# A transformer's last stage (attention projection, routing, expert products) worked by pairs of tiles, with fewer scatter transfers under way

## The diff under test

The last stage works on two tiles, or two blocks, at a time: one `pP` bank, one `xT` buffer, one copy on ScalarE and one semaphore step for a pair. PSUM is laid out anew: the transposes have two banks, and four from the second group on, when the banks of the router and of the ranks are free. In the expert products TensorE transposes two, later three, pairs ahead. The count of each expert's tokens comes from one matmul to all partitions, and its prefix sum is made on VectorE in place of a second matmul; routing steps are placed earlier in VectorE's and TensorE's programs. `NO`, the number of tiles whose scatters may be under way, goes from 8 to 2.

```diff
-    NB, NX, NY, NS_, NO = 4, 4, 2, 4, 8
+    NB, NX, NY, NS_, NO = 4, 4, 2, 4, 2
...
+    NP, AP = NT // 2, ALL // 2
+    WIDE = BLOCKS[0] // 2
 
...
-    xT = [mem.sb(f"xT{f}", [P, DC, P]) for f in range(4)]
+    xT = [mem.sb(f"xT{f}", [P, 2, DC, P]) for f in range(4)]
...
-    pP = [mem.ps(f"pP{u}", [P, 512]) for u in range(3)]
-    pT = [mem.ps(f"pT{u}", [P, DC, 2 * P]) for u in range(2)]
-    pL, pRk, pC = (mem.ps(n, [P, 512]) for n in ("pL", "pRk", "pC"))
+    bank = [mem.ps(f"bank{n}", [P, 512]) for n in range(8)]
+    pP, pTn, pL, pRk, pC = bank[0:3], bank[3:7], bank[5], bank[6], bank[7]
+
+    def pT(n):
+
+        return pTn[n % 2] if n < NP + WIDE else pTn[n % 4]
+
+    def lead(j):
+        return 2 if j < WIDE - 2 else 3
...
-            def add(t):
-                dve.wait_ge(projected, t + 1)
-                v.tensor_tensor(X[:, t, :], X[:, t, :], pP[t % 3][:, 0:D], ALU.add).then_inc(x_ready, 1)
-                dve.drain()
-                v.bn_stats(st[:, t, :], X[:, t, :])
+            def add(p):
+                dve.wait_ge(projected, p + 1)
+                v.tensor_tensor(X[:, 2 * p:2 * p + 2, :], X[:, 2 * p:2 * p + 2, :], pP[p % 3][:, :].rearrange("p (a d) -> p a d", a=2), ALU.add).then_inc(x_ready, 1)
+                dve.drain()
+                for a in range(2):
+                    v.bn_stats(st[:, 2 * p + a, :], X[:, 2 * p + a, :])
...
+            def keep_rank(b):
+                dve.wait_ge(ranked, b + 1)
+                v.tensor_copy(A(kept), pRk[:, :].rearrange("p (t e) -> p t e", e=E1)).then_inc(rank_taken, 1)
+
+            def offsets(g):
+                dve.wait_ge(ranked, last_batch[g] + 1)
+                v.tensor_scalar(nbi[:, :], pC[:, 0:E1], float(P - 1), None, ALU.add)
                 dve.drain()
                 v.tensor_scalar(nbi[:, :], nbi[:, :], 7, None, ALU.arith_shift_right)
                 dve.drain()
-                v.tensor_copy(nbb[:, :], nbi[:, :]).then_inc(blocks_ready, 1)
-
-            def offsets(g):
-                dve.wait_ge(prefixed, g + 1)
-                v.tensor_copy(off[:, :], pC[:, P:P + E1])
-                v.tensor_scalar(low[:, :], pC[:, P + E1:P + 2 * E1], col[:, 0:1], None, ALU.is_le)
-                dve.drain()
+                v.tensor_copy(nb[:, :], nbi[:, :])
+                v.tensor_copy(sb_[:, :], nbi[:, :])
+                dve.drain()
+                a = sb_
+                for n, c in ((1, sa), (2, sb_), (4, sa), (8, sb_), (16, sa)):
+                    v.tensor_tensor(c[:, n:], a[:, n:], a[:, :E1 - n], ALU.add)
+                    v.tensor_copy(c[:, :n], a[:, :n])
+                    dve.drain()
+                    a = c
+                v.tensor_tensor(off[:, :], sa[:, :], nb[:, :], ALU.subtract)
+                v.tensor_scalar(low[:, :], sa[:, :], col[:, 0:1], None, ALU.is_le)
+                dve.drain()
+                v.tensor_scalar(off[:, :], off[:, :], float(P), None, ALU.mult)
                 v.tensor_reduce(wcol[:, :], low[:, :], AX, ALU.add)
                 dve.drain()
                 v.tensor_scalar(wcol[:, :], wcol[:, :], float(E1 - 1), None, ALU.min).then_inc(wcol_ready, 1)
 
             def places(b):
                 u = b % 2
-                dve.wait_ge(ranked, b + 1)
-                v.tensor_tensor(A(t1), pRk[:, :].rearrange("p (t e) -> p t e", e=E1), per(off[:, :]), ALU.add)
+                if b == last_batch[batch_group[b]]:
+                    v.tensor_tensor(A(t1), pRk[:, :].rearrange("p (t e) -> p t e", e=E1), per(off[:, :]), ALU.add).then_inc(rank_taken, 1)
+                else:
+                    v.tensor_tensor(A(t1), A(kept), per(off[:, :]), ALU.add)
...
-            for t in range(NT):
-                add(t)
-                b, x = (t - TPB) // TPB, t % TPB
+            for p in range(NP):
+                add(p)
+                b, x = p // 8 - 1, p % 8
                 if b >= 0:
                     if x == 0:
                         norms(b)
+                    if x == 1:
+                        scaled(b)
                     if x == 2:
-                        scaled(b)
+                        first(b)
+                    if x == 3:
+                        second(b)
                     if x == 4:
-                        first(b)
-                    if x == 6:
-                        second(b)
-                    if x == 8:
                         count(b)
-                    if x == 10:
                         less(b)
-                if t == 27:
-                    blocks(0)
-                if t == 29:
+                if p == 14:
                     offsets(0)
-                if t == 30:
                     places(0)
-                if t == 33:
+                if p == 17:
                     name(0)
-                if t == 34:
                     weights(0)
-                if t == 46:
+                if p == 22:
+                    keep_rank(1)
+                if p == 23:
                     weights(1)
-                if t == 59:
-                    blocks(1)
-                if t == 61:
+                if p == 30:
                     offsets(1)
-                if t == 62:
                     places(1)
             places(2)
-            name(1)
             norms(3)
             scaled(3)
+            name(1)
             first(3)
             second(3)
             count(3)
             less(3)
-            blocks(2)
             offsets(2)
             places(3)
...
-                if n >= NT + 4:
-                    act.wait_ge(multiplied, n - NT - 3)
+                if n >= NP + 4:
+                    act.wait_ge(multiplied, n - NP - 3)
                 elif n >= 4:
                     act.wait_ge(l_done, n - 3)
-                s.activation(xT[n % 4][:, :, :], pT[n % 2][:, :, 0:P], ACT.Copy).then_inc(xT_ready, 1)
...
+                s.activation(yout[q % NY][:, 2 * j % NB:2 * j % NB + 2, :].rearrange("p a d -> p (a d)"), pP[j % 3][:, :], ACT.Copy).then_inc(y_ready, 1)
...
+            following = 0
+            for j in range(AP):
+                while following <= min(j + lead(j), AP - 1):
+                    turn(NP + following)
+                    following += 1
                 product(j)
...
                 product(j)
                 if j == 4:
                     root(B - 1)
-                if 8 <= j < 8 + TPB:
-                    centre(NT - TPB + j - 8)
-                if j == 26:
+                if 6 <= j < 14:
+                    centre(48 + 2 * (j - 6))
+                    centre(48 + 2 * (j - 6) + 1)
+                if j == 14:
                     exponentials(B - 1)
-                if 28 <= j < 28 + TPB:
-                    restore(j - 28)
-                if 68 <= j < 68 + 3 * TPB:
-                    restore(j - 68 + TPB)
+                if 15 <= j < 23:
+                    restore(2 * (j - 15))
+                    restore(2 * (j - 15) + 1)
+                if 36 <= j < 60:
+                    restore(16 + 2 * (j - 36))
+                    restore(16 + 2 * (j - 36) + 1)
...
-            def project(t):
-                c = t // 4
-                if t % 4 == 0:
+            def project(p):
+                c = p // 2
+                if p % 2 == 0:
                     pe.wait_ge(a_loaded[c % 2], 16 * (c // 2 + 1))
-                if t >= 3:
-                    pe.wait_ge(x_ready, t - 2)
-                for a in range(DC):
-                    last = mm(pP[t % 3][:, 0:D], ay[:, c % 2, a, t % 4 * P:(t % 4 + 1) * P], Wo[:, a, :], start=(a == 0), stop=(a == DC - 1))
+                if p >= 3:
+                    pe.wait_ge(x_ready, p - 2)
+                for w in range(2):
+                    f = 2 * (p % 2) + w
+                    for a in range(DC):
+                        last = mm(pP[p % 3][:, w * D:(w + 1) * D], ay[:, c % 2, a, f * P:(f + 1) * P], Wo[:, a, :], start=(a == 0), stop=(a == DC - 1))
                 last.then_inc(projected, 1)
 
             def turn(n, src):
-                if n >= 2:
-                    pe.wait_ge(xT_ready, n - 1)
-                for a in range(DC):
-                    last = nc.tensor.transpose(pT[n % 2][:, a, 0:P], src[:, a * P:(a + 1) * P], ident[:, :])
+
+                for w in range(2):
+                    for a in range(DC):
+                        last = nc.tensor.transpose(pT(n)[:, (w * DC + a) * P:(w * DC + a + 1) * P], src[:, w, a * P:(a + 1) * P], ident[:, :])
                 last.then_inc(turned, 1)
...
             def rank(b):
+
                 pe.wait_ge(masks_ready, b + 1)
                 if b:
-                    pe.wait_ge(dest_ready, b)
+                    pe.wait_ge(rank_taken, b)
+                if b == last_batch[batch_group[b]]:
+                    mm(pC[:, 0:E1], onesb[:, :], Inc[b % 2][:, TPB - 1, :], start=True, stop=True)
                 mm(pRk[:, :], notb[:, :], Mb[b % 2][:, :, :].rearrange("p t e -> p (t e)"), start=True, stop=False)
```

(216 more changed lines are left out.)

## The computation

```python
    x = x + _L1_attn_ref(...)                  # ends with  out @ Wo.T
    x = x + _L1_ffn_ref(_layernorm(x), router_w, expert_weights)

    # _L1_ffn_ref: E = 32 experts, D = 256, TOP_K = 2
    logits = jnp.einsum('bsh,eh->bse', x, router_w)
    rw = jax.nn.softmax(logits, axis=-1).reshape(T, E)
    vals, idx = jax.lax.top_k(rw, TOP_K)
    w_masked = jnp.zeros_like(rw).at[jnp.arange(T)[:, None], idx].set(vals)
    for w_e, W_e in (w_masked.T, expert_weights):     # a scan
        acc = acc + x_flat * w_e[:, None] @ W_e
```

## The kernel as it stood

| | us |
|---|---|
| median time of 3 runs | 3113.69 (3113.58 to 3115.18) |
| the profiled execution's own time | 3116.64 |
| its span in the profile | 3114.9 |
| first projection matmul of the last stage starts at | 2624.7 |
| first expert product starts at | 2772.7 |
| last expert product starts at | 3061.3 |
| busy over the whole span: TensorE, VectorE, ScalarE, GpSimd | 2578.4, 1686.7, 1804.6, 753.8 |

### Profiler output for the unedited kernel

How to read it: one execution, slowest core, us unless ns; L and a number is a source line. 1 busy time by engine, 2 the same in 40 slices (tenths; PEclk the granted TensorE clock), 3 DMA queues, 4 the chain that set the end, 5 groups by cost and what they waited for, 6 DMA issues and landing times. The chain is left out here.

```text
span 3114.9 us, 66604 instructions
## 1 busy us (share of the span) xinstructions
PE 2578.4 (83%) x24169; PEld 1419.3 (46%) x24173; DVE 1686.7 (54%) x2594; ACT 1804.6 (58%) x2958; POOL 753.8 (24%) x1062
## 2 busy tenths in 40 slices
PE   5979789798517778599559999999999998889993
PEld 2444445344305556366323333333333334766772
DVE  4675866857674455377455455445544453761123
ACT  2433433334243332345269999999999995356751
POOL 1202102021000000068422122112211210347456
PEclk9989999999758887799779999999999998889996
DMA  6710000000000000144737656664666552558887
GB/s 198 267 39 1 1 1 1 1 1 1 21 14 1 0 0 0 17 127 137 155 88 133 112 97 132 125 113 96 134 125 112 95 96 69 156 187 296 276 278 263
DMA packets 263834, 308.78 MB, mean 99 GB/s; under 512 B 112640, under 2 KB 192016, under 8 KB 263440
## 3 DMA queue, kind: packets, MB, share of 16 engines
q1 hardware_dynamic: 251280, 271.48, 35.5%
q0 software_dynamic: 12288, 33.57, 3.2%
HBM read 157.37 MB, written 147.59 MB: 98 GB/s over the span
## 5 line engine op out<-in xcount | busy, mean ns | idle before, releaser
L1642 ACT ACTIVATE at_PT<-at_pS 128x1024 f32<-128x1024 f32 (+2 forms) x1152 | 1001.6, 1276 | 6.9 <-PE at_pS L1669 6.9
L1500 POOL TENSOR_SCALAR_AFFINE_SELECT at_PT<-at_PT 128x256 f32<-128x256 f32 (+1 forms) x384 | 196.5, 521 | 818.6 <-ACT at_PT L1642 818.3
L1669 PE MATMUL at_pS<-hd_QT,hd_KT 99*32 99x512 bf16 (+3 forms) x5120 | 316.2, 351 | 6.5 <-DVE at_QT L1614 5.0
L1669 PE MATMUL at_pS<-at_QT,at_KT 99*32 99x512 bf16 (+3 forms) x5120 | 315.4, 349 | 1.9 <-issue 0.4
L1590 DVE COPY at_OT<-at_pO 128x512 f32<-128x512 f32 x64 | 44.3, 691 | 473.7 <-PE at_pO L1687 469.3
L1687 PE MATMUL at_pO<-at_PT,at_V 128*32 128x512 f32 (+3 forms) x2560 | 285.7, 529 | 0.3 <-POOL at_PT L1500 0.3
L1687 PE MATMUL at_pO<-at_PT,hd_V 128*32 128x512 f32 (+3 forms) x2560 | 284.7, 529 | 0.0
L455 ACT ACTIVATE la_ft<-la_ft 128x1024 f32<-128x1024 f32 x128 | 135.2, 1056 | 254.8 <-DVE la_ft L329 254.8
L2194 PE MATMUL tl_pP<-tl_W,tl_xT 128*128 x896 | 241.8, 393 | 21.6 <-ACT tl_yout L2080 14.1
L1669 PEld LDWEIGHTS at_pS<-hd_QT,hd_KT 99*32 99x32 bf16 x5120 | 110.2, 95 | 267.8 <-ACT at_PT L1642 178.1
L1669 PEld LDWEIGHTS at_pS<-at_QT,at_KT 99*32 99x32 bf16 x5120 | 110.3, 95 | 262.0 <-ACT at_PT L1642 176.5
(11 more groups left out here) (325 smaller groups left out, 4400.7 us busy)
## 6 DMA issues: line engine op xcount, KB each, us to landing
tl_xin<-rows_in SPq DMA_DIRECT2D x56, 512.0 KB, 5.2
rows_out<-tl_yout SPq DMA_DIRECT2D x56, 512.0 KB, 3.6
score_terms<-at_parts SPq DMA_DIRECT2D x60, 384.0 KB, 5.7
rows_in<-la_zeros SPq DMA_DIRECT2D x8, 2048.0 KB, 7.5
rotated_qk<-qk_qkT SPq DMA_DIRECT2D x16, 1024.0 KB, 4.3
at_qk<-rotated_qk SPq DMA_DIRECT2D x60, 256.0 KB, 4.3
rows_in<-la_zeros SPq DMA_DIRECT2D x4, 3072.0 KB, 11.9
values<-qk_rv SPq DMA_DIRECT2D x64, 192.0 KB, 4.6
```

Source lines behind the costliest of these rows:

```text
L1500: nc.gpsimd.affine_select(out=d, in_=d, compare_op=ALU.is_ge, fill=0.0, base=0, pattern=of, channel_multiplier=-1).then_inc(masked, 1)
L1642: nc.scalar.activation(PT[u % 6][:, 0:banks, 0:width], pS[u % 3][:, 0:banks, 0:width], ACT.Exp, scale=HD ** -0.5).then_inc(exp_done, 1)
L1669: last = mm(pS[u % 3][r:r + 32, b, col:col + 512 - off], KT[par][0:KS, h, kb * P + r:kb * P + r + 32], QT[par][0:KS, h, c * 512 + off:(c + ...
```

## Expected

It took the first part as bound by TensorE and VectorE handovers, the second by TensorE with DMA close behind, the end by GpSimd's gathers. 3114 - 10 - 8 + 4 = 3100 us, range 3081 to 3117 us.

## Timing with the edit

The edit cost 0.51% of the run time.

The kernel after takes 3131.13 us (median of 8 runs, 3128.22 to 3134.76), the kernel before 3115.62 us beside it: a ratio of 1.0051, with a 95% interval of 1.004 to 1.0062. It is slower by about 16 us. The profiled execution took 3133.45 us, its span is 3130.7 us.

What follows compares the result with a forecast made beforehand.

Steps and rivals of the forecast that it cites:

- charged 4 us for it: Second group of the last stage: the limit of four scatter transfers was to cost 4 us.
- the landing: Scatters: a transfer lands in a median of 3.6 us, at most 6.4; two tiles need about 1.25 + 3.6 us.
- The prediction's own way to a slower time: Second group: landings near 6.4 us, two tiles 7.6 us, group 40 us later, about 3135 us; slower by over 0.2%: 0.13.
- The first gain: Projection, before transposes of X: half of 13.8 us idle, 7 us, plus 3 us for the clock, 10 us.
- The second gain: Expert products: half of 21.6 us idle, 0.048 us a block; only the first 160 of 224 blocks count, about 8 us.
- the last group's speed: End of the last stage: a faster third group would only wait for GpSimd, so the last 64 blocks add no gain.

## Review

### Why the prediction was wrong

The kernel was forecast to take 3100 us, faster by 14 us; it took 3131.13 us, slower by about 16 us.

The main cause is the limit of four scatter transfers under way, those of two tiles in place of eight. With the limit alone put into the kernel before, it took 1.005 times as long (3126.97 us against 3112.59 us); with the limit alone put back to eight tiles in the kernel after, it was back at 1.0009 (3114.73 us). The prediction had this mechanism and charged 4 us for it. The mis-sized term is the landing: it set 3.6 us, the median of all 128 scatters, so that two tiles would take 1.25 + 3.6 us and a little more, about the 5.0 us that their four issues take anyway. The scatters that count, the second group's, run beside the expert products. There the median landing was 4.3 us (2.4 us in the earlier stretch), and no median decides: a tile waits for the later of two landings, and wherever GpSimd stood over 0.6 us, 6.1 us on average had passed since the issue that it waited for. Two tiles took 6.2 us on average over the group (100.0 us for 64 transfers), and 8.1 us in the stretch read in the timeline, in place of 5.1 us. From its first scatter to the first load of its rows the second group took 101.2 us in place of 83.2 us. That 18 us is on the path: the load waits for the whole group, and TensorE stood 25.8 us for it.

The prediction's own way to a slower time, 3135 us, lies close to the measured time by luck. It had the right cause, landings nearer 6.4 us and 7.6 us for two tiles, but it added 40 us for the group and took off 18 us of gains. Measured were 18 us for the group and no gain: two tiles took 7.7 us in the second quarter of the group only, and once TensorE had run dry the limit cost nothing.

The first gain, 10 us in the projection, was too large. It rested on halving the 13.8 us that TensorE idles before the transposes of X, and on 3 us for the clock. That idle time rose to 21.3 us; what was won is that the second group's scatters begin 4.5 us sooner, and TensorE's mean granted clock from 2700 to 2750 us went from 0.82 to 0.87 of full speed.

The second gain, 8 us in the products, did not come, and here the reading was wrong, not a size. The idle time of 21.6 us before the products was taken for a handover to ScalarE, which pairs would halve, because the profile names ScalarE as the releaser. With every expert number fixed in the program in place of a register load, and nothing else changed, that idle time was 0.0 us and the kernel before took 0.9948 times as long, 16 us less. The trace of the kernel before already held this: each of its 50 longer idle times before a product ends 0.55 to 0.72 us after a register load, and ScalarE's copies had ended 0.35 us or more before that load did. A pair still loads two expert numbers: with pairs and the limit back at eight tiles 16.5 us of idle time stayed, and from the first load to the first gather of the second group it took 135.7 us, 134.5 us before. No run shows a gain of the pairs in the products. With fixed experts that same stretch took 129.0 us with pairs and 117.7 us without, and the kernel with pairs (3102.63 us, ratio 0.9964) was no faster than the one without (3094.98 us, 0.9948); the pairs then waited 22.2 us for loads in place of 12.4 us.

The prediction was right that the last group's speed hardly counts for the end: from the second group's first gather to the end it took 129.5 us before, 132.5 us after, and 130.0 us with pairs and eight tiles, for 96 gathers about 1.25 us apart. With fixed experts and no pairs, where the products ran fastest, it was still 128.3 us.

What is left open: why some register loads take three times as long as others; how the 0.55 us between the end of a load and the product divide between the check of the number, the address worked out from it and the loading of the weights, since the fixed experts took all of these away; and why the pairs wait longer for their loads when no register load holds them up. That two loads ahead of a pair cost more than one ahead and one in the middle fits the 1.26 us that such two loads take one behind the other with no product between them, but no run tests this further.

### What to carry to other kernels

Size a limit on transfers under way by the landing time in the stretch where the transfers that gate something run, and by its slow landings, not by a median over the whole kernel: four under way were too few where 6.8 us passed from an issue to its release (2784.24 to 2791.08 us), eight were enough. A releaser named for short idle times that recur in a loop is a guess. Before a handover is widened, look in the trace at what the engine's own program did just ahead of them, register instructions included, or take the other suspect out for one run: here a fixed expert number took all of that idle time away and left the copies as they were.

### What the runs showed of the hardware

Reading an expert number into a register for each block and addressing the weights by it cost about 16 us of 3112 us (ratio 0.9948 without both) and appears in no row of its own: the profile does not count register instructions as busy, and the idle time stands under the engine whose semaphore came last, or under "issue". The trace records 224 such loads by TensorE in the kernel before: 0.294 us the shortest, 0.315 us in the median, 1.547 us the longest. Putting two such loads side by side ahead of a pair's waits raised TensorE's idle time before the products from 16.5 to 29.9 us and the time by about 13 us. The Trainium skill, page "DMA: Bandwidth & Descriptors", section "Latency and other measured facts", gives a floor of about 600 ns for a `tensor_load`. The trace, which names each such register load TENSOR_LOAD, does not agree: 159 of the 224 took less.
